# Strip 0 of a masked graph attention: halves, copies and column work at other places, and two near sums taken together

## What was changed

ScalarE copies turned-row group 0 ahead of the columns and group 1 at chunk step 6, and takes the high part of the edge product after value row 7; VectorE takes its low part after the last value row. High and low half 4 are made at step 5, ahead of exponent 5 and mask product 5, where they stood at step 6. The gate columns come at step 3 instead of 4, and four of their small operations in the loop of the projections. TensorE takes near sums 5 and 6 of the first tile ahead of both attended sums.

```diff
--- before.py
+++ after.py
@@ -249,6 +249,7 @@
         LATE_HIGH = (5, 6, 7)
 
         V_AT = {0: range(0, T)}
+        EDGE_SPLIT = 7
 
         def under(first, size):
             return -(-(first + size - v_at) // (D * 4)) if first + size > v_at else 0
@@ -493,14 +494,19 @@
                 nc.scalar.activation(ghat[:, :], smt[:, :, 4], ACT.Exp, bias=gb0, scale=-0.01).then_inc(cols_ok, 1)
                 nc.scalar.activation(eps_col[:, :], smt[:, :, 5], ACT.Exp, bias=gbk, scale=0.01).then_inc(cols_ok, 1)
                 act.wait_ge(cols_ok, 1)
+            spread(0)
             columns()
             for k in range(NK + 4):
 
                 if k == 2:
                     split_high(0)
                     split_high(1)
-                elif 4 <= k < NK + 2:
+                elif 4 <= k < NK + 2 and k != 6:
                     split_high(k - 2)
+                if k == 5:
+                    split_high(4)
+                if k == 6:
+                    spread(1)
                 s = k // CPS - 2
                 tiles = [UT * s + u for u in range(UT)]
                 if 2 <= k < NK:
@@ -522,11 +528,10 @@
                 if k in V_AT:
                     for t in V_AT[k]:
                         v_high(t)
-                if 2 <= k < 4:
-                    spread(k - 2)
-                if k == 3:
-                    act.wait_ge(g_mm, 1)
-                    nc.scalar.activation(g_hl[:, 0], acc[2][:, :].rearrange("p (m d) -> p m d", m=KC), ACT.Copy, scale=G_SCALE).then_inc(g_hi, 1)
+                        if t == EDGE_SPLIT:
+                            act.wait_ge(g_mm, 1)
+                            nc.scalar.activation(g_hl[:, 0], acc[2][:, :].rearrange("p (m d) -> p m d", m=KC), ACT.Copy,
+                                                 scale=G_SCALE).then_inc(g_hi, 1)
                 if 2 <= k - 7 < S_GROUPS:
                     spread(k - 7)
                 if k % CPS == 2 and s >= 1:
@@ -847,6 +852,12 @@
                     v.tensor_scalar(bcol[:, 0:SOON], smt[:, 0:SOON, 4], -0.99, LN_K, ALU.mult, ALU.add).then_inc(bcol_ok, 1)
                 if p - 1 in LATE_HIGH:
                     weight_low(EARLY + LATE_HIGH.index(p - 1))
+                if p == PAIRS - 3:
+                    vec.wait_ge(w_split, len(GROUPS))
+                    for q, part in enumerate((whi, wlo)):
+                        v.tensor_copy(qt[:, q, :, OWN:OWN + 1], part[:, :, ND:ND + 1]).then_inc(nd_ok, 1)
+                    v.tensor_scalar(half_sm[:, :], unsc64[:, G_SM:G_SM + 1], 0.5, None, ALU.mult).then_inc(gate_cols, 1)
+                    free(v.reciprocal(inv_sa[:, :], unsc64[:, G_SA:G_SA + 1]))
                 if p == PAIRS - 2:
                     bound(0, None)
             columns_soon(SOON, T)
@@ -868,17 +879,12 @@
 
             def gate_columns():
 
-                vec.wait_ge(w_split, len(GROUPS))
-                for q, part in enumerate((whi, wlo)):
-                    v.tensor_copy(qt[:, q, :, OWN:OWN + 1], part[:, :, ND:ND + 1]).then_inc(nd_ok, 1)
                 vec.wait_ge(cols_ok, 2)
                 v.tensor_scalar(eps_col[:, :], eps_col[:, :], EPS_ATT, None, ALU.mult).then_inc(cols_ok, 1)
                 vec.wait_ge(v_loaded, 16)
                 for n in range(2):
                     v.tensor_scalar(rab[:, :, n], smt[:, :, 2 + n], vecs[:, V_BAB - V_BG + n:V_BAB - V_BG + n + 1], 0.5, ALU.add,
                                     ALU.mult).then_inc(gate_cols, 1)
-                v.tensor_scalar(half_sm[:, :], unsc64[:, G_SM:G_SM + 1], 0.5, None, ALU.mult).then_inc(gate_cols, 1)
-                free(v.reciprocal(inv_sa[:, :], unsc64[:, G_SA:G_SA + 1]))
 
             def denominators(i):
 
@@ -949,9 +955,13 @@
                 if k == 2:
                     split_low(0)
                     split_low(1)
-                elif 4 <= k < NK + 2:
+                elif 4 <= k < NK + 2 and k != 6:
                     split_low(k - 2)
                     next(ending, None)
+                if k == 5:
+                    split_low(4)
+                if k == 3:
+                    gate_columns()
                 if k % CPS == 4 and s >= 0:
                     for i in tiles:
                         low(i)
@@ -977,8 +987,6 @@
                         v_low(t)
                         if t == 1:
                             value_columns()
-                if k == 4:
-                    gate_columns()
                     vec.wait_ge(g_hi, 1)
                     v.scalar_tensor_tensor(out=g_hl[:, 1], in0=acc[2][:, :].rearrange("p (m d) -> p m d", m=KC), scalar=G_SCALE,
                                            in1=g_hl[:, 0], op0=ALU.mult, op1=ALU.subtract).then_inc(g_lo, 1)
@@ -1298,7 +1306,12 @@
             for k in range(CPS, NK):
 
 
-                if k % CPS == 0 or k == NK - 2:
+                if k == CPS:
+                    near(k, 0)
+                    near(k + 1, 0)
+                    attended(k, 0)
+                    attended(k + 1, 0)
+                elif k % CPS == 0 or k == NK - 2:
                     products(k, 0)
                     products(k + 1, 0)
                 elif k % CPS > 1 and k != NK - 1:
```

## The program it belongs to

```
h = relu(layernorm(x))
# layer 0
attn_a = sigmoid([adj @ h, h] @ Wa.T + ba);  attn_b = sigmoid([adj @ h, h] @ Wb.T + bb)
hs = h @ W_sa;  scores = s_left[:, None] + s_right[None, :]        # s = hs @ a_sa halves
e = where(adj != 0, exp(-leaky_relu(scores, 0.01)), 0)
x_a = (e / (e.sum(1) + 1e-5)) @ hs;   x_b = adj @ (h @ W_gcnb) + b_gcnb
x = x + sigmoid(attn_a * x_a + attn_b * x_b)
# layer 1
h = relu(layernorm(x));  g = h @ edge_w;  e = g @ g.T              # edge product: edge_w @ edge_w.T
edge_att = softmax(where(adj > 0, e, -9e15), 1);  node_att = softmax(h @ node_w, 0)
x = x + adj * (node_att * edge_att) @ (h @ weight) + bias
```

## Where the time went without the edit

| | before |
|---|---|
| median of 3 runs | 462.82 us (461.78 to 515.94) |
| profiled execution, its time | 462.58 us |
| its span (slowest of 8 cores) | 460.8 us (458.0 to 460.8) |
| TensorE matmul busy | 436.8 us, 95% |
| VectorE busy | 405.8 us, 88% |
| ScalarE busy | 356.5 us, 77% |
| mean granted TensorE clock | 0.985 to 0.993 |

### Profiler output for the unedited kernel

How to read it: one execution, slowest core, us unless ns; L and a number is a source line. 1 busy time by engine, 2 the same in 40 slices (tenths; PEclk the granted TensorE clock), 3 DMA queues, 4 the chain that set the end, 5 groups by cost and what they waited for, 6 DMA issues and landing times.

```text
span 460.8 us, 10544 instructions; the slowest of 8 cores (458.0 to 460.8 us)
## 1 busy us (share of the span) xinstructions
PE 436.8 (95%) x4083; PEld 380.6 (83%) x4083; DVE 405.8 (88%) x953; ACT 356.5 (77%) x700; POOL 74.9 (16%) x131
## 2 busy tenths in 40 slices
PE   8698999788999999999999999999999999998697
PEld 8577988567888888888888888888888888897475
DVE  1798859899999999999999999999999985578984
ACT  1234789999998999889889898989899943548770
POOL 1136400023325221223010101010101000000000
PEclk9989999989999999999999999999999999999799
DMA  6927400355868696768665646465655212810001
GB/s 179 272 60 109 76 2 2 52 79 78 116 112 106 108 137 119 105 113 124 104 106 87 106 82 110 76 110 83 110 88 104 30 48 66 232 47 1 1 1 38
DMA packets 38530, 41.24 MB, mean 89 GB/s; under 512 B 5680, under 2 KB 29392, under 8 KB 38480
## 3 DMA queue, kind: packets, MB, share of 16 engines
q0 software_dynamic: 16432, 24.93, 38.2%
q1 hardware_dynamic: 21280, 14.69, 11.7%
q10 hardware_dynamic: 768, 0.95, 0.8%
HBM read 61.65 MB, written 3.83 MB: 142 GB/s over the span
## 4 chain that ended last, share of the span: by engine, by line
PE 79%; DVE 10%; ACT 5%; DMA 4%; issue 2%; SPq 0%; DVEq 0%; ACTq 0%
PE acc L1260 30%; PE acc L1272 29%; PE acc L234 6%; PE acc L1385 5%; DMA work<-in_x 4%; ACT work L430 1%; DVE work L789 1%; DVE yv L1035 1%; DVE yv L776 1%; PE turn L1163 1%; DVE stats L697 1%; PE acc L1337 1%; ACT work L471 1%; ACT yv L404 1%; PE acc L1338 1%
## 5 line engine op out<-in xcount | busy, mean ns | idle before, releaser
L1272 PE MATMUL acc<-yv,work 128*128 128x257 f16 x1352 | 171.0, 274 | 6.3 <-DVE work L735 4.6
L1260 PE MATMUL acc<-yv,work 128*128 128x258 f16 x1352 | 169.7, 273 | 0.0
L1272 PEld LDWEIGHTS acc<-yv,work 128*128 128x128 f16 x1352 | 131.4, 98 | 26.6 <-DVE work L735 6.0
L1260 PEld LDWEIGHTS acc<-yv,work 128*128 128x128 f16 x1352 | 130.8, 97 | 18.3
L430 ACT ACTIVATE work<-work,bcol 128x256 f32<-128x256 f32 x338 | 141.9, 500 | 5.2 <-DVE work L735 5.2
L789 DVE SCALAR_TENSOR_TENSOR work<-work 128x256 f32<-128x256 f32 (+3 forms) x181 | 116.5, 648 | 1.6 <-ACT work L430 1.6
L735 DVE SCALAR_TENSOR_TENSOR work<-work 128x1280 f16<-128x1280 f16 (+1 forms) x65 | 100.2, 1543 | 2.9 <-ACT work L471 2.9
L471 ACT ACTIVATE work<-work 128x1280 f16<-128x1280 f32 (+1 forms) x65 | 84.8, 1306 | 7.3 <-DVE work L789 6.9
L336 POOL DMA_DIRECT2D work<-in_strips x65 | 35.3, 543 | 244.7 <-PE acc L1272 225.3
L234 PE MATMUL acc<-whi,ht 128*128 128x256 f16 (+2 forms) x224 | 41.5, 281 | 4.7 <-DVE ht L723 3.1
L234 PE MATMUL acc<-wlo,ht 128*128 128x256 f16 (+2 forms) x112 | 31.4, 280 | 0.0
(11 more groups left out here) (167 smaller groups left out, 544.4 us busy)
## 6 DMA issues: line engine op xcount, KB each, us to landing
work<-in_strips POOLq DMA_DIRECT2D x52, 320.0 KB, 4.7
work<-in_strips POOLq DMA_DIRECT2D x13, 384.0 KB, 4.7
xin<-in_x SPq DMA_DIRECT2D x13, 256.0 KB, 3.3
work<-h_rows SPq DMA_DIRECT2D x2, 1536.0 KB, 11.8
work<-in_x SPq DMA_DIRECT2D x3, 768.0 KB, 16.2
mask<-in_strips POOLq DMA_DIRECT2D x13, 128.0 KB, 4.7
h_rows<-hparts SPq DMA_DIRECT2D x13, 128.0 KB, 1.8
mask<-in_strips POOLq DMA_DIRECT2D x13, 80.0 KB, 4.9
```

Source lines behind the costliest of these rows:

```text
L1260: nc.tensor.matmul(bank_a(i)[:, 0:D + 2], a_ring[:, k % AR, j - a, c], yv[:, j, (Y_HI, Y_LO)[q], :], start=(j == 0 and q == 0), stop=(j == ...
L1272: mm = nc.tensor.matmul(bank_w(i)[:, 0:D + 1], x_ring[:, k % XR, q, j - a, c], yv[:, j, (V_HI, V_CROSS)[q], 0:D + 1], start=(j == 0 and q ...
```

## A guess before measuring

TensorE was taken to bound the kernel, its 6.3 us of waits up to the start of strip 1 being the most recoverable. 462.8 - 0.5, and a little for cores that wait longer, gave 462.2 us, range 460.4 to 464.0.

## Measured

About level: a run takes 0.34% more time than it did.

| | before | after |
|---|---|---|
| median of 7 runs | 462.40 us | 463.77 us (462.83 to 464.57) |
| ratio to before | | 1.0034, 95% interval 1.0021 to 1.0047 |
| profiled execution, its time | 462.58 us | 464.1 us |
| its span (slowest of 8 cores) | 460.8 us | 462.3 us (459.2 to 462.3) |
| span, median over the 8 cores of all runs compared | 459.0 us (18 runs) | 461.0 us (7 runs) |

The change makes the kernel slower by a third of a per cent, 1.4 us between the medians and 1.6 us by the ratio. The middle core (the median of all cores' spans) loses 2.0 us. Ratios, and the spans of the middle core, leave out the few executions in which one die or both ran long at a lower granted clock. (The 18 runs of before are those made beside later experiments.)

What follows compares the result with a forecast made beforehand.

Steps and rivals of the forecast that it cites:

- last step: Sum at low half 6: VectorE arrives only some 0.5 us sooner, so 462.8 - 0.5 and a little: 462.2 us.
- strongest way to slower: Waits of 1 to 2.5 us bunch between 101 and 107 us, granted clock falls to 0.71: about 464 us.
- No wait of TensorE from about 108 us to the last stage: TensorE never waits there, so only its passage of strip 0 and the start of strip 1 counts.
- First copy of the turned row free: ScalarE's first turned-row copy fits into its 0.75 us of idle time ahead of the gate column.
- Low half 0 later by 0.6 us, high half 2 sooner by 0.9, TensorE some 3 us early at strip 1: Strip 0: first wait grows 0.6 us, high half 2 starts about 0.9 us sooner; TensorE reaches strip 1 some 3 us sooner.
- Half 4 ahead of chunk 5 ends two waits: Making half 4 ahead of chunk 5 ends two TensorE waits; TensorE reaches strip 1 some 3 us sooner.
- Low half 6 sooner by 0.5 us: At the next gate in strip 1, low half 6, VectorE arrives only some 0.5 us sooner than its 105.41 us.
- Clock: Between 101 and 107 us, only as a risk: granted clock falls to 0.71, four microseconds on unhidden work, about 464 us.

## Afterwards

### Why the prediction was wrong in direction, though in its range

**The main cause.** The kernel got slower, 1.0034 of the time before, because TensorE's granted clock was at the lower of its two levels behind the wait for low half 6, on all eight cores, at a place where no later wait hides it. The piece of 39.5 us from the first near sum to just behind chunk 5, the stretch below, became 40.7 to 42.0 us. With idle transposes in the three waits ahead of that point, and nothing else altered, it was 39.17 us on all cores with the clock at 1.00. In this stretch the clock alone is thus worth 2.4 us by the median of the cores, and the change without it would have gained 0.3.

**The step that failed.** The forecast was 462.2 us, a little faster. Its last step took the 0.5 us that VectorE gains as the result, at an unchanged clock, although the same paragraph said that TensorE would idle more ahead of halves 5 and 6. What the runs showed in its place is 0.3 us gained at low half 6 and 2.4 us lost behind it to the lower clock. The fall of the clock was in the forecast only as its strongest way to slower, with 464 us; it happened on all eight cores, in both profiled executions of the changed kernel. That the range, up to 464.0 us, held was luck: the first seven runs gave 463.8, nine later ones 464.4.

On the slowest core TensorE was idle 0.90, 0.91 and 2.03 us in the seven microseconds up to low half 6; before, there was one wait there, of 0.9 or 1.7 us. The Trainium skill, "TensorE: Matmul & The Clock Gate", Part 1, says that the slow clock is the default state and that activity lifts it. The trace agrees: putting idle transposes into the waits was enough to keep the clock at 1.00.

**Point by point.**

- No wait of TensorE from about 108 us to the last stage: held. From just behind chunk 5 to the last attended sum every core took 277.23 or 277.24 us, before and after.
- First copy of the turned row free: held. ScalarE made it in the time in which it had stood idle, and the gate column began 1.0 us ahead of the first near sum in both kernels.
- Low half 0 later by 0.6 us, high half 2 sooner by 0.9, TensorE some 3 us early at strip 1: held. Counted from the first near sum of all, low half 0 began 0.5 us later and high half 2 1.0 us sooner. On the slowest core the first near sum of strip 1 came 27.05 us after the first near sum of all; before, it came at 30.12.
- Half 4 ahead of chunk 5 ends two waits: half right. The wait for low half 4 (0.70 us on the slowest core) was gone, the one for low half 3 was still there, with 0.78 us.
- Low half 6 sooner by 0.5 us: right in kind, measured 0.32 counted from the first near sum. The forecast had ScalarE's short wait for mask product 4 (it measured 0.47 us), but gave the move of half 4 ahead of chunk 5 no price. It has one: with half 4 put back at its old step, low half 6 came another 0.57 us sooner, as ScalarE then did not stand for mask product 4 and began exponent 6 sooner by 0.6 us.
- Clock: missed, above. The kernel before already had such falls, on seven of its eight cores, and each was followed by a wait of TensorE that its slow matmuls only shortened. On the slowest core the granted clock averaged 0.71 from 90 to 94 us. There twenty matmuls of the attended sum took 4.04 us, and the wait for low half 3 behind them was 0.67 us; the second pair of rows is core 3, whose clock was still up there:

```profile
91.36 4.04 PE L1272 MATMUL acc<-yv,work 128*128 128x257 f16 x20 [0.73 <-DVE work L735]
96.07 2.37 PE L1272 MATMUL acc<-yv,work 128*128 128x257 f16 x20 [0.67 <-DVE work L735]
...
88.56 2.43 PE L1272 MATMUL acc<-yv,work 128*128 128x257 f16 x20 [0.73 <-DVE work L735]
93.27 5.69 PE L1272 MATMUL acc<-yv,work 128*128 128x257 f16 x35 [2.28 <-DVE work L735]
```

Core 3 had its fall from 94 to 98 us,

```profile
94.00:98.00 4.00, 4.00 (x23) 2.92 (x22) 4.00 (x4) 4.00 (x9) 1.81 (x3) 0.57 0.24 23
```

and its wait for low half 6 was then 0.88 us instead of 1.68. Its stretch was 39.47 us, the same as on the one core whose clock never fell there (39.49). In the changed kernel the clock is still down when the wait for low half 6 is over, and every slow matmul behind it counts. Those ahead of it still cost nothing: on the slowest core the five of high half 6 took 0.96 us instead of 0.72, and the wait was 2.03 us instead of 2.27.

**Which part of the change does it.** Two parts were tried. The two near sums taken first, put alone into the kernel before, left it at 1.0001 (0.9987 to 1.0015). The changed kernel without them had a longer stretch on four of eight cores and took 1.0017 (1.0000 to 1.0034). The changed kernel with half 4 back at its old step had it on three and took 0.9997 (0.9983 to 1.0011). With both parts in place all eight cores lose, in two profiled executions. So each of the two makes it worse in the presence of the rest. Half 4 alone, and the moved copies and columns alone, were not tried. With half 4 back and the remaining wait filled with 30 idle transposes the kernel took 461.4 us, 0.9975 (0.9961 to 0.9989), with the clock at 1.00 on all eight cores, while the changed kernel on the same chip took 464.4.

**What stays open.** Filling the waits of the changed kernel brought its middle core back from 461.0 to 458.9 us, but its time, that of the slowest core, came out at 1.0014 (0.9994 to 1.0033), which neither shows a gain over the kernel before nor excludes most of the loss. In its one profiled execution the slowest core lost 1.3 us behind the last attended sum, where the change has no part; what the slowest cores of the other runs spent is not known. Why the clock fell behind one wait of 2.24 us on three cores and not on five is not known either.

### What to carry to other kernels

Call the work that an engine must wait for a gate, here low half 6. When a change lets the bounding engine reach a gate sooner but does not move the gate, the time won is turned into waiting, and for TensorE waiting was not neutral here. Look at how much it idles ahead of the gate, and at whether a later wait is left to hide slow matmuls. Slow matmuls ahead of a wait cost nothing as long as the wait outlasted them, and behind the last wait they cost in full. Idle transposes into a free bank, somewhat shorter than the wait, are a cheap test of it. With half 4 back they kept the clock up on all eight cores, where it had fallen on three, so they may also be the remedy.

### What the runs showed of the hardware that I had not expected

In the changed kernel the clock fell although no single wait there was above 2.27 us. It also fell at different places on cores that run the same program: with TensorE's old order at chunk 5 two cores had it down between 99 and 104 us, four between 104 and 112, and two not at all. So one pattern of waits gives stretches of 39.17 us and 40.8 us side by side, and the kernel's time is that of the slowest of the eight.
